# A perceiver block on eight cores: row scale ahead of head norms, sums ahead of outputs, and gathering matmuls placed elsewhere

## What was changed

On ScalarE the row scale is computed before the head norm; on VectorE the small eps_h operation comes before the reduction of the squares. On TensorE, the sums of both halves of the weights are issued before the outputs. The gather of the means goes to layer one in place of three spacers, that of the residual to layer one in place of two spacers, and that of layer one's outputs to layer two right behind its projections; two spacers stand where its parts did, and one. One spacer less is issued ahead of each layer. The broadcast sums of squares move from bank 0 to bank 2, as bank 0 now collects x2 from layer one on.

```diff
--- before.py
+++ after.py
@@ -267,7 +267,7 @@
 
 
         turn_ps, qk_ps, v_ps, sl_ps = bank[0], bank[1], bank[2][:, 0:P], banks[:, 4:8, 0:2 * NQ]
-        ss_ps, sums_b_ps, x2_ps, qt_ps = bank[3][:, 0:1], bank[0][:, 0:NQ], bank[0], bank[1][:, 0:P]
+        ss_ps, sums_b_ps, x2_ps, qt_ps = bank[3][:, 0:1], bank[2][:, P:P + NQ], bank[0], bank[1][:, 0:P]
         att_t_ps, sums_ps, ol_ps, kt_ps = bank[1], bank[2][:, P:2 * P], bank[3][:, 0:P], bank[2][:, 2 * P:4 * P]
         logits_ps, experts_ps, wgt_ps, fold_ps = bank[2], bank[4:8], bank[3], bank[1]
 
@@ -670,7 +670,7 @@
 
             for L in range(2):
                 n = L + 1
-                keep_clock(2)
+                keep_clock(1)
 
                 if L == 0:
                     pe.wait_ge(up_ready, DC)
@@ -687,10 +687,11 @@
 
                 if L == 0:
                     sum_squares_spread()
-                    keep_clock(3, bank[7])
+                    gather_means()
                 else:
-                    gather_means()
-                    gather_residual()
+                    pe.wait_ge(wo_centred, 6)
+                    for e in range(2):
+                        gather_latent(0, e)
                     pe.wait_ge(el_ready, 2)
                 for i in range(2 * GL):
                     pe.matmul(sl_ps[:, i, :], ident_b[:], mask_b[:].unsqueeze(1).to_broadcast([P, 2, NQ]),
@@ -702,11 +703,7 @@
                 q_turn = qn[:].rearrange("p h d -> p (h d)")
                 pe.transpose(kt_ps[:, P:2 * P], q_turn[:, 0:P], ident).then_inc(k_turned, 1)
                 pe.transpose(qt_ps, q_turn[:, P:2 * P], ident).then_inc(q_turned, 1)
-                if L == 0:
-                    keep_clock(2)
-                else:
-                    pe.wait_ge(wo_centred, 6)
-                    gather_latent(0, 0)
+                keep_clock(2)
                 pe.wait_ge(qt_ready, n)
                 pe.wait_ge(kt_ready, n)
                 for r in range(2):
@@ -717,10 +714,7 @@
                             ins = pe.matmul(sl_ps[tok, i, :], kq_t[at, tok], q_t[at, :, tok],
                                             start=False, stop=True, skip_group_check=True)
                     ins.then_inc(sl_full, 1)
-                if L == 0:
-                    keep_clock(1, bank[1])
-                else:
-                    gather_latent(0, 1)
+                keep_clock(1, bank[1])
 
 
                 pe.wait_ge(vone_ready, n)
@@ -740,11 +734,14 @@
                 outputs, sums = turned
                 pe.wait_ge(el_ready, 2 * L + 1)
                 weigh_latent(0, sums)
-                weigh_latent(0, outputs)
                 pe.wait_ge(el_ready, 2 * L + 2)
                 weigh_latent(1, sums)
-                weigh_latent(1, outputs)
-                keep_clock(2, bank[1])
+                for r in range(2):
+                    weigh_latent(r, outputs)
+                if L == 0:
+                    gather_residual()
+                else:
+                    keep_clock(2, bank[1])
                 pe.wait_ge(olt_ready, n)
                 if L == 0:
                     for e in range(2):
@@ -887,16 +884,16 @@
                 act.activation(sq_t[:], h_t[L][:], ACT.Square).then_inc(sqt_ready, 1)
                 act.wait_ge(qk_full, n)
                 act.activation(squares[:], qk_ps[:, 0:QKH], ACT.Square).then_inc(sq_ready, 1)
-                act.wait_ge(ms_h_ready, n)
                 act.wait_ge(eps_ready, n)
-                inv_sqrt(r_h[:], ln_h[:], ms_h[:], r_h_ready, 1.0 / DH, eps_h[:, L:L + 1])
-                act.wait_ge(ss_full, n)
                 factor, at = ((1.0 + RMS_EPS) / D, 1) if L == 0 else (1.0 / D, 2)
                 inv_sqrt(scale[:, L:L + 1], log_u[:, L:L + 1], ss_ps, scale_ready, factor, eps(at, P))
+                act.wait_ge(ms_h_ready, n)
+                inv_sqrt(r_h[:], ln_h[:], ms_h[:], r_h_ready, 1.0 / DH, eps_h[:, L:L + 1])
                 act.wait_ge(scale_ready, n)
                 act.wait_ge(v_lat_full, n)
                 if L == 0:
                     act.wait_ge(ones_set, 6)
+                    act.wait_ge(sums_b_full, 1)
                 else:
                     act.wait_ge(ol_full, L)
                 for f in range(2):
@@ -907,7 +904,6 @@
                 act.wait_ge(k_turned, n)
                 act.activation(kq_t[:, 0:2 * P], kt_ps, ACT.Copy).then_inc(kt_ready, 1)
                 if L == 0:
-                    act.wait_ge(sums_b_full, 1)
                     inv_sqrt(a_scale[:], a_log[:], sums_b_ps, a_scaled, 1.0 / D, eps(0, P))
                 for r in range(2):
                     act.wait_ge(sl_full, 2 * L + r + 1)
@@ -1054,12 +1050,12 @@
                 tab = C_ROPE + 2 * DH * L
                 cos = const[:, tab:tab + DH].unsqueeze(1).to_broadcast([P, NH, DH])
                 sin = const[:, tab + DH:tab + 2 * DH].unsqueeze(1).to_broadcast([P, NH, DH])
-                dve.wait_ge(sq_ready, n)
-                dve.tensor_reduce(ms_h[:], heads(squares[:]), AX.X, ALU.add).then_inc(ms_h_ready, 1)
                 factor, add = ((1.0 + RMS_EPS) / D, RMS_EPS * LN_EPS) if L == 0 else (1.0 / D, RMS_EPS)
                 dve.wait_ge(ss_full, n)
                 dve.tensor_scalar(eps_h[:, L:L + 1], ss_ps, RMS_EPS * factor, RMS_EPS * add,
                                   ALU.mult, ALU.add).then_inc(eps_ready, 1)
+                dve.wait_ge(sq_ready, n)
+                dve.tensor_reduce(ms_h[:], heads(squares[:]), AX.X, ALU.add).then_inc(ms_h_ready, 1)
                 dve.tensor_tensor(heads(t2[:])[:, :, 0::2], x[:, :, 1::2], sin[:, :, 0::2], ALU.mult)
                 dve.tensor_tensor(heads(t2[:])[:, :, 1::2], x[:, :, 0::2], sin[:, :, 1::2], ALU.mult)
                 link(dve.tensor_tensor(heads(t1[:]), x, cos, ALU.mult))
```

## The program it belongs to

```python
def qk_norm(x):
    return x * jax.lax.rsqrt(jnp.mean(x * x, axis=-1, keepdims=True) + EPS)
def sdpa(q, k, v, mask):
    scores = jnp.einsum('bhqd,bhkd->bhqk', q, k) / np.sqrt(HD).astype(np.float32)
    scores = jnp.where(mask, scores, jnp.float32(-1e+30))
    probs = jax.nn.softmax(scores, axis=-1)
    return jnp.einsum('bhqk,bhkd->bhqd', probs, v)
...
x = hidden
x = x + global_latent_attn(rmsnorm(x, norm1_w), g_wq, g_kv_down, g_k_up, g_v_up, g_wo)
x = x + local_gqa_attn(rmsnorm(x, norm2_w), l_wq, l_wk, l_wv, l_wo)
```

## The kernel as it stood

| | |
|---|---|
| time, median of 3 runs | 91.59 us (91.51 to 91.99) |
| the profiled execution: its time, and its span | 91.57 us, 89.8 us |
| cross-attention, to the end of its output projection | about 0 to 63.2 us |
| layer one, layer two, experts and store | about 63.5, 72.3, 81 us to the next |
| busy share over the span: TensorE, VectorE, ScalarE, GpSimd | 91%, 46%, 46%, 42% |
| granted TensorE clock in the 40 slices of the page | 9 tenths or more in each |
| TensorE idle in layer one before k is transposed | 0.71 us |
| expert matmuls (L775) on the chain that ended last | 2.64 and 1.04 us |

### One profiled run, no edit

The page is one execution under the profiler, slowest core; times in us unless marked ns, Lnnn a source line. Parts: engine busy times, 40 slices in busy tenths (PEclk is TensorE's granted clock), DMA queues, the critical chain, the costliest instruction groups (busy, mean ns, idle before and its releaser), DMA issues.

```text
span 89.8 us, 2565 instructions; the slowest of 8 cores (89.1 to 89.8 us)
## 1 busy us (share of the span) xinstructions
PE 81.4 (91%) x1095; PEld 59.5 (66%) x1095; DVE 41.4 (46%) x95; ACT 41.3 (46%) x92; POOL 37.3 (42%) x61
## 2 busy tenths in 40 slices
PE   5998969899999999899999999999968897989970
PEld 1334837679797898787758888889744575435630
DVE  0216379976497595045465134007261135115940
ACT  5120564902542657986444764650267226424100
POOL 3130079599940003999899999200004000005000
PEclk9999999999999999999999999999999999999999
DMA  1969999999930000000000000000000000000001
GB/s 26 259 182 256 299 259 333 339 338 327 294 124 15 0 0 0 7 0 7 4 7 4 0 7 4 7 0 0 7 0 0 0 0 7 0 0 0 0 7 29
DMA packets 2988, 7.07 MB, mean 79 GB/s; under 512 B 280, under 2 KB 1568, under 8 KB 2848
## 3 DMA queue, kind: packets, MB, share of 16 engines
q1 hardware_dynamic: 2976, 6.90, 25.8%
HBM read 6.83 MB, written 0.07 MB: 77 GB/s over the span
## 4 chain that ended last, share of the span: by engine, by line
PE 65%; ACT 10%; DVE 10%; DMA 6%; issue 3%; POOL 1%; SPq 1%; DVEq 0%; ACTq 0%
PE banks L526 12%; PE banks L462 9%; PE banks L551 8%; PE banks L476 7%; DMA wk<-wk_dram 6%; DVE maxima L984 5%; PE banks L490 4%; PE banks L775 4%; PE banks L536 3%; PE banks L667 3%; PE banks L576 2%; PE banks L684 2%; PE banks L424 2%; PE banks L735 1%; PE banks L502 1%
## 5 line engine op out<-in xcount | busy, mean ns | idle before, releaser
L984 DVE TENSOR_REDUCE maxima<-banks 128x2 f32<-128x896 f32 (+2 forms) x16 | 15.3, 988 | 8.6 <-PE banks L490 8.6
L872 ACT ACTIVATE probs<-banks 128x1024 f32<-128x1024 f32 (+1 forms) x14 | 13.5, 963 | 7.6 <-PE banks L536 7.6
L825 ACT ACTIVATE k_hi<-banks,const 128x448 fp32r<-128x448 f32 (+2 forms) x8 | 4.8, 596 | 10.6 <-PE banks L462 10.6
L324 POOL TENSOR_TENSOR ctx_lo<-raw,ctx_hi 128x448 fp32r<-128x448 f32 (+2 forms) x6 | 6.0, 1021 | 8.4 <-ACT ctx_hi L810 8.4
L551 PE MATMUL banks<-probs,v 128*17 128x64 f32 (+1 forms) x416 | 8.3, 220 | 0.3 <-ACT probs L872 0.3
L424 PE MATMUL banks<-warm 128*128 128x512 bf16 x19 | 6.9, 535 | 1.0 <-DVE warm L947 1.0
L476 PE MATMUL banks<-w_hi,ctx_hi 128*128 128x256 f32 (+1 forms) x26 | 7.8, 300 | 0.0
L551 PEld LDWEIGHTS banks<-probs,v 128*17 128x17 f32 (+1 forms) x416 | 6.1, 97 | 2.2 <-issue 1.3
L476 PE MATMUL banks<-w_lo,ctx_hi 128*128 128x256 f32 (+1 forms) x26 | 7.4, 283 | 0.0
L476 PE MATMUL banks<-w_hi,ctx_lo 128*128 128x256 f32 (+1 forms) x26 | 7.2, 278 | 0.0
L971 DVE SCALAR_TENSOR_TENSOR k_lo<-banks,const,k_hi 128x448 fp32r<-128x448 f32 (+2 forms) x8 | 5.1, 632 | 4.2 <-ACT k_hi L825 4.2
(11 more groups left out here) (191 smaller groups left out, 175.1 us busy)
## 6 DMA issues: line engine op xcount, KB each, us to landing
ew<-expert_w_dram SPq DMA_DIRECT2D x1, 2048.0 KB, 15.9
raw<-ctx_t_dram SPq DMA_DIRECT2D x2, 448.0 KB, 8.6
wo_pad<-wo_dram SPq DMA_DIRECT2D x1, 512.0 KB, 12.5
raw<-ctx_t_dram SPq DMA_DIRECT2D x1, 449.0 KB, 10.9
lqkv<-l_wqkv_dram SPq DMA_DIRECT2D x1, 384.0 KB, 12.2
raw<-ctx_t_dram SPq DMA_DIRECT2D x1, 256.0 KB, 3.3
wk<-wk_dram SPq DMA_DIRECT2D x1, 256.0 KB, 5.8
wq<-wq_dram SPq DMA_DIRECT2D x1, 256.0 KB, 6.3
```

The source lines that it names most:

```text
L324: pool.tensor_tensor(ctx_lo[:, e, c], raw_part(n)[1][:, e], ctx_hi[:, e, c].bitcast(F32), ALU.subtract).then_inc((lo0_ready, lo1_ready)[e], 1)
L825: act.activation(k_hi[:, c, cols(n)], k_bank[(DC * n + c) % 2][:, 0:width(n)], ACT.Identity, bias=bk_col[:, c:c + 1]).then_inc(khi_ready, 1)
L872: act.activation(probs[s % PR][0:r, :, 0:n].rearrange("p h t i q -> p h t (i q)"), s_bank[0:r, s % SC * 2:s % SC * 2 + 2, 0:n * HALF * NQ] ...
L984: dve.tensor_reduce(maxima[:, c, 2 * f:2 * f + 2, n], max_banks(c, n, f)[:, :, 0:width(n, real=True)], AX.X, ALU.max).then_inc(m_taken, 1)
```

## Forecast, written ahead of the run

Between 63.5 and 81 us no engine is full; a chain of dependent steps bounds the kernel, so only the last to arrive counts. Gains of 0.95 + 0.1 + 0.05 + 0.05 = 1.15 us give 90.45 us, range 90.1 to 91.1.

## Timing with the edit

Change in run time: +1.9%.

The changed kernel takes 93.63 us (median of 4 runs, 92.70 to 95.13) against 91.61 us of the kernel before (91.51 to 91.99): a ratio of 1.0186, 95% interval 1.0154 to 1.0219. It is slower.

The account below looks back on a forecast made before the run.

Parts of the forecast that it names:

- the row scale first: Both attention layers: row scale before head norm lets v_bd copies and qn finish earlier, so q turns sooner; about 0.95 us together.
- the sums ahead of the outputs: End of each attention layer: the last sums matmul no longer waits behind the outputs; 0.1 us for two layers.
- layer one's outputs gathered elsewhere: Layer two: without the 0.65 us gather ahead of them, the scores start 0.05 us earlier.
- a spacer less ahead of each layer: TensorE ahead of each layer: removing one spacer matmul gains up to 0.05 us each.
- full clock over gaps of 0.7 us: Whole profile page: full clock held throughout over such gaps, so a fall to 1.2 GHz was held unlikely.
- the 0.03 for slower: Whole kernel: the chance given to a slower result, against 0.87 faster by over 0.5% and 0.1 within 0.5%.
- strongest rival: Fewer spacers and idle TensorE before layer two's turns drop the clock; 3.7 us expert matmuls double: about 94 us, held unlikely.
- filling of a wait: Layer one: gathering means takes 0.9 us for spacers of 0.65, done as k is ready; worth nothing or 0.05 us slip.

## Afterwards

### Why the prediction was wrong

**The measured outcome and its main cause.** 90.45 us was forecast, faster by 1.2%; 93.63 us was measured, slower by 1.9%. The main cause is the clock of TensorE, lost for want of one spacer matmul ahead of layer one. With one spacer there instead of two, TensorE stands idle 0.26 us for the copy of the rows. In the profiled run of the changed kernel the granted clock of one core, core 5, then goes from 2.4 to 1.2 GHz at 63.29 us, 0.13 us into the projections, and stays there for 10.2 us; that core ends 3.5 us after core 6, which kept its clock. Below, a fallen core is one with a mean clock of 0.97 or less. With the two spacers put back and all else as changed, the kernel takes 90.54 us (90.26 with the one ahead of layer one only), and with one spacer less ahead of each layer and nothing else changed the kernel before goes from 91.57 to 92.90 us. Over all runs whose clocks are on record, those of kernels with one spacer ahead of layer one had a fallen core in 18 of 29 runs, 32 of 232 cores; those of kernels with two had none in 32 runs (256 cores, none under 0.991). The metric takes the slowest of eight cores, so a loss that strikes a core in 14% of the cases strikes the time in most runs: the estimate from 14%, were cores independent, is 1 - 0.86^8 = 70% of the runs, and 62% were seen. That all four timed runs of the changed kernel had one is also luck (at 62% a run, an estimate of 15%), and a sample with a run at 90.4 us would not be a surprise.

The Trainium skill, "TensorE: Matmul & The Clock Gate", section "The HAM clock gate", says that the gate knows two rates only, 1.2 and 2.4 GHz, and that it looks at how busy TensorE has been in a window that runs freely, without a restart when a kernel begins. The traces agree on the two levels: the stretches on either side of a fall have a granted clock of 1.00 and 0.50. That another core falls in another run would fit a window that runs freely, but no run here shows the window itself.

**The forecast where the clock held.** On a core that kept its clock the terms below add up to 1.10 + 0.12 + 0.07 + 0 = 1.29 us, against 1.15 forecast, and seven cores became about 1.3 us faster.

**Step: the row scale first, 0.95 us over two layers.** Right, and a little more. On core 6 of the changed kernel the first projection to the turn of q takes 2.97 us in layer one and 2.93 in layer two, where it was 3.50 in both: 1.10 us. The copies of v_bd start 0.14 and 0.12 us after the head norm does, and qn, the scaled q, is the last to come. The surplus is in qn: it was forecast 0.07 us earlier, and counted from the first projection it is ready after 2.81 instead of 2.94 us, and in layer two after 2.81 instead of 2.93.

**Step: the sums ahead of the outputs, 0.1 us.** Right. From the start of e_s to the logarithm of the sums it takes 1.17 us instead of 1.23, in both layers: 0.12 us.

**Step: layer one's outputs gathered elsewhere, 0.05 us.** Right in size: in layer two the turn of q to e_s takes 1.34 instead of 1.41 us. It doesn't show in the time: with one spacer ahead of each layer and all gathers back in their old places, the two runs in which every core kept its clock took 90.39 and 90.46 us, and with the gathers moved and both spacers back the four runs took 90.17 to 90.68.

**Step: a spacer less ahead of each layer, up to 0.05 us each.** This is the step that failed, and it is wrong in sign. I took the spacer for a small delay and priced its removal as a gain. From the start of the copy of the rows to the first projection it takes 0.44 us in the kernel before (63.23 to 63.67, and 71.96 to 72.40) and 0.44 us after (62.84 to 63.28, and 70.97 to 71.41): the projections wait for the copy, and the spacer was done by then. Its removal gains nothing where the clock holds, and lets the clock fall on some core in most runs: by itself it cost the kernel before 1.33 us (91.57 to 92.90), and with the rest of the change in place it cost 3.1 us (90.54 to 93.63).

**Step: full clock over gaps of 0.7 us, so a fall is unlikely.** Wrong, and this is where the range and the 0.03 for slower went astray. The prediction named a fall of the clock as its strongest rival, but with the wrong place and the wrong evidence. That the clock held over gaps of up to 0.7 us elsewhere did not settle what a gap of 0.26 us does at another place. The fall was looked for at the expert matmuls, at a price of 3.7 us, and it came in layer one, and cost 3.5 us between the spans of the fallen core and core 6. That the rival's time of about 94 us lies near the measured one is luck: another stretch ran at half clock.

**What the gathers did.** They were priced at full clock, as filling of a wait, and at full clock that is right: on core 6 k is turned in layer one at 66.11 us, 0.14 us after v_bd is ready. At half clock the wait is too short for them, and they are on the chain. The timeline of core 5, the fallen core of the changed kernel:

```profile
66.31 0.28 DVE L1069 TENSOR_TENSOR qn<-raw,r_h 128x128 f32<-128x128 f32 x1
66.39 0.58 ACT L901 ACTIVATE v_bd<-banks,scale 64x32 f32<-64x32 f32 x2 [0.41 <-PE banks L646]
67.15 0.28 PEld L656 LDWEIGHTS banks<-bv_wo_hi,ones 128*128 128x128 f32 x1
...
67.60 0.61 PE L697 MATMUL banks<-mask_b,ident_b 128*128 128x128 bf16 x4
...
68.00 0.42 PE L701 MATMUL banks<-const,kn 128*128 128x128 f32 x1
```

q and v are ready at 66.97, but TensorE is still at the gather of the means and then the mask, and turns k at 68.00. Layer one, from its first projection to that of layer two, takes 11.75 us there and 8.13 on core 6. Spacers at half clock hold TensorE much the same: on the fallen core of the kernel before with one spacer less, v_bd is ready at 66.53 us and k is turned at 67.40, 0.87 us later, where it is 1.03 us with the gathers. So the price lies in how long the clock stays low. The runs also show what the gathers do to the low clock: with layer one's gathers in place of spacers all 9 fallen cores had a mean clock of 0.909 to 0.939; with the spacers there all 23 had 0.957 to 0.961. In the two traces of a fall the low stretch is 10.2 and 6.8 us. So falls were seen only where the spacer was missing, and with gathers in the stead of layer one's spacers they were longer. Whether that comes from the gathers' own form or from the want of the spacers was not separated. That the gathers would also make a fall more frequent is not shown: the counts are 9 of 72 cores with them in layer one and 23 of 160 without.

**What stays open.** Two cores, one of the changed kernel and one of that kernel with the gathers back in their old places, had a mean clock of 0.981 and spans of 89.3 and 89.0 us, some 1 us over those that kept their clock; both kernels have one spacer ahead of layer two too, but no trace was taken of either. Nor is there a trace of the three cores with a mean clock of 0.909 and spans of 93.3 to 94.8 us, all with gathers in layer one; how long they stayed low is not known. And what makes this gap weigh more than others was not measured: in the kernel with two spacers ahead of layer one and one ahead of layer two, the same gap of 0.26 us stood ahead of layer two, and none of 32 cores fell.

### What to carry to other kernels

A matmul whose result nobody reads is not free time to be taken back: before one is removed, look whether the next real one waits for something else (then there is nothing to gain), and what work stands before it. Then count whether the clock still holds without it. Read spans and clocks core by core first: a change can speed up seven cores by 1.3 us and lose by the eighth. Where an event strikes a core by chance, count it over all cores and runs, as a median or a ratio of chosen runs shows only part of it. And work put into a free stretch is free only at the clock at which the stretch was measured.

### What the runs showed of the hardware

A gap of 0.26 us on TensorE was followed by half the clock on some cores, one to four of the eight in a run with a fall, while a gap of 0.71 us in layer one of the kernel before was not. Ahead of the gap, on core 5 of the changed kernel, stood 3.9 us of matmuls of 64 columns (58.61 to 62.52 us) and one spacer. The same gap of 0.26 us stood on all eight cores of that run, and one fell. The timeline of the kernel before at this place, with its two spacers, shows how little separates the two:

```profile
63.03 0.59 PE L424 MATMUL banks<-ident_b 128*128 128x512 bf16 x2
...
63.67 0.76 PE L684 MATMUL banks<-w_lat,h_t 128*64 128x160 f32 x8
```

The spacers end at 63.62 and the projections begin at 63.67. With that second spacer, which adds 0.21 us of work, 256 of 256 cores held their clock; without it 32 of 232 fell.

The low stretch does not last the same time everywhere: in the two traces that show one, it ended after 6.8 us where three spacers and two more ran in layer one, and after 10.2 us where gathers stood in their place. The price goes with it. Counted from each core's own first projection of layer one to its end, to take out that cores start at different times, the fallen core of the changed kernel takes 28.3 us (63.16 to 91.5) and its core 6 24.7 us (63.28 to 88.0), 3.6 us more for 10.2 us of half clock; in the kernel before with one spacer less it is 28.3 us (62.72 to 91.0) against 26.1 us of its core 6 (63.41 to 89.5), which kept its clock, 2.2 us more for 6.8 us. Each is about a third of the low stretch.
